# Routed layers of an audio encoder: second layer one tile later, a 64-expert layer's results stored by slot

## The diff under test

Three things are done in `moe`. In the loop of the layers with two matmul layers, the second layer of tile j-1 now follows the first layer of tile j+1 in TensorE's list (`back = 1`; before it was tile j's), VectorE's copy of `yo` moves along with it, and `eh` has three buffers instead of two. The 64-expert layer is called with `late=True`, so its results are stored by slot from ScalarE's list and gathered by token on GpSimd behind the loop, 2 x 22 indirect gathers. In the routing block the logits come ahead of the turning of the rows, the marks are made in K parts, the expert numbers are copied earlier and the first 8 tiles' weights are loaded there; in the last block the bias matmuls come first, into a bank for each group.

```diff
+        wb = sb("wb", [128, UN, WE])
+        def load_weights(sp, j):
+            e = sp.value_load(eid[0:1, j:j + 1], min_val=0, max_val=E - 1)
+            sp.dma_start(wb[:, j % UN, :], w_dram[ds(e, 1), :, :].rearrange("o p n -> p (o n)")).then_inc(w_loaded[j % UN], 16)
...
@@ routing block
+                sp.wait_ge(eid_ready, 1)
+                for j in range(UN):
+                    load_weights(sp, j)
...
-                    turn(g)
                 if code is not None:
                     pe.wait_ge(r_kept, NRC)
                 for t in range(NTT):
                     last = logits(t)
                 last.then_inc(logits_ready, 1)
+                for g in range(NG):
+                    turn(g)
...
@@ loop, TensorE
-                for j in range(NTILE):
+                for j in range(NTILE + back):
                     if j + 2 < NTILE:
                         turn(j + 2)
                     if F and j + 1 < NTILE:
                         first_layer(j + 1)
-                    second_layer(j)
+                    if j >= back:
+                        second_layer(j - back)
...
@@ loop, VectorE
-                for j in range(NTILE):
+                for j in range(NTILE + back):
                     if j + 2 < NTILE:
                         turn(j + 2)
-                    keep(j)
+                    if j >= back:
+                        keep(j - back)
...
@@ loop, ScalarE
                 def hidden(j):
                     act.wait_ge(up, j + 1)
-                    if j >= 2:
-                        act.wait_ge(down, j - 1)
+                    if j >= 3:
+                        act.wait_ge(down, j - 2)
...
                 for j in range(NTILE):
                     if F:
                         hidden(j)
...
                     if late:
                         act.wait_ge(y_ready, j + 1)
                         act.dma_start(ys[j * ST:(j + 1) * ST, :], yo[:, j % UN, :]).then_inc(given[j % UN][0], 16)
...
@@ last block, GpSimd
                         for t in range(t0, t1):
-                            pool.indirect_dma_start(gk[:, 0, t, :], None, ys,
-                                                    bass.IndirectOffsetOnAxis(ap=place[:, t:t + 1], axis=0)).then_inc(loaded[g], 16)
+                            for b in range(t, KB, NTT):
+                                pool.indirect_dma_start(gk[:, b // NTT, t, :], None, ys,
+                                                        bass.IndirectOffsetOnAxis(ap=place[:, b:b + 1], axis=0)).then_inc(loaded[g], 16)
...
@@ silu_ffn
-                shared=(ws, c[:, 4:6], c[:, 6:7], total, DSH), beside=RecurTaps(nc, c1, taps))
+                shared=(ws, c[:, 4:6], c[:, 6:7], total, DSH), beside=RecurTaps(nc, c1, taps), late=True)
```

More of the change, by code:

```diff
@@ L1710, in moe @@
         cT = sb("cT", [E, NT])
+        wb = sb("wb", [128, UN, WE])
+        w_loaded = ctx.enter_context(stage(nc, " ".join(f"w_loaded{j}" for j in range(UN))))
+        def load_weights(sp, j):
+            e = sp.value_load(eid[0:1, j:j + 1], min_val=0, max_val=E - 1)
+            sp.dma_start(wb[:, j % UN, :], w_dram[ds(e, 1), :, :].rearrange("o p n -> p (o n)")).then_inc(w_loaded[j % UN], 16)
         with ExitStack() as c1:
@@ L1750, in moe @@
                 stage(nc, "r_ready r_kept rows_turned rows_kept rows_stored logits_ready up h_ready down base_kept b2_ready"))
-            (dc, exp_ready, exped, combined, counted, e_ready, e_turned, r_marked, t_marked, p_marked, b_marked, inverted) = c1.enter_context(
-                stage(nc, "dve_chain exp_ready exped combined counted e_ready e_turned r_marked t_marked p_marked b_marked inverted"))
+            (dc, exp_ready, exped, combined, counted, e_ready, e_turned, eid_ready, r_marked, t_marked, p_marked, b_marked,
+             inverted) = c1.enter_context(
+                stage(nc, "dve_chain exp_ready exped combined counted e_ready e_turned eid_ready r_marked t_marked p_marked b_marked inverted"))
             block = c1.enter_context(nc.Block())
@@ L1824, in _ @@
                 nc.tensor.transpose(P[0:1, 1, 0:TT], ef[:, :], cst["ident"][0:TT, 0:TT]).then_inc(e_turned, 1)
-                pe.wait_ge(r_marked, 1)
-                pe.wait_ge(p_marked, 1)
-                pe.wait_ge(b_marked, 1)
                 for b in range(KB):
+                    if b % NTT == 0:
+                        pe.wait_ge(r_marked, b // NTT + 1)
+                        pe.wait_ge(p_marked, b // NTT + 1)
+                        pe.wait_ge(b_marked, b // NTT + 1)
                     last = nc.tensor.matmul(P[:, 0, 0:2 * NTILE], ohr[:, b, :], planes[:, b, :, :].rearrange("p c n -> p (c n)"),
@@ L1872, in _ @@
                 nc.scalar.activation(t, t, ACT.Exp).then_inc(exped, 1)
-                act.wait_ge(t_marked, 1)
-                nc.scalar.activation(planes[:, :, 0, :], oht[:, :, :], ACT.Copy, scale=index[:, 1:2]).then_inc(p_marked, 1)
+                for k in range(K):
+                    at = slice(k * NTT, (k + 1) * NTT)
+                    act.wait_ge(t_marked, k + 1)
+                    nc.scalar.activation(planes[:, at, 0, :], oht[:, at, :], ACT.Copy, scale=index[:, 1:2]).then_inc(p_marked, 1)
             @block.vector
@@ L1941, in _ @@
                     link(v.tensor_reduce(slot[:, k, :], cb_[:, :, :], AX.X, ALU.add))
+                    if k == 0:
+                        dve.wait_ge(e_turned, 1)
+                        v.tensor_copy(eid[:, :], P[0:1, 1, 0:NTILE]).then_inc(eid_ready, 1)
                 link(v.tensor_copy(si[:, 0, :], slot[:, :, :].rearrange("p k t -> p (k t)")))
@@ L1947, in _ @@
                 link(v.tensor_copy(sf[:, :, :], si[:, 1:3, :]))
[L1948 to L1954, removed]
+                for k in range(K):
+                    at = slice(k * NTT, (k + 1) * NTT)
+                    by_tile, by_row = [TT, NTT, NTILE], [TT, NTT, ST]
+                    v.tensor_tensor(oht[:, at, :], iota16[:, 0:NTILE].unsqueeze(1).broadcast_to(by_tile),
+                                    sf[:, 1, at].unsqueeze(2).broadcast_to(by_tile), ALU.is_equal).then_inc(t_marked, 1)
+                    v.tensor_tensor(ohr[:, at, :], iota16[:, 0:ST].unsqueeze(1).broadcast_to(by_row),
+                                    sf[:, 0, at].unsqueeze(2).broadcast_to(by_row), ALU.is_equal).then_inc(r_marked, 1)
+                    dve.wait_ge(t_marked, k + 1)
+                    v.tensor_tensor(planes[:, at, 1, :], oht[:, at, :], iota16[:, at].unsqueeze(2).broadcast_to(by_tile),
+                                    ALU.mult).then_inc(b_marked, 1)
                 share = [gate[0][:, :] if capacity is None else keepg[:, 0, :], gate[1][:, :] if K == 2 else None]
@@ L1959, in _ @@
                     link(v.tensor_tensor(wg[:, :, :], wg[:, :, :], cb_[:, :, :], ALU.add))
-                dve.wait_ge(e_turned, 1)
-                link(v.tensor_copy(eid[:, :], P[0:1, 1, 0:NTILE]))
                 dve.wait_ge(inverted, 1)
@@ L1980, in moe @@
         with ExitStack() as c1:
-            wb = sbuf(nc, c1, "wb", [128, UN, WE])
             xi = sbuf(nc, c1, "xi", [ST, UN, D])
             xT = sbuf(nc, c1, "xT", [D, UN, ST])
-            eh = sbuf(nc, c1, "eh", [128, 2, max(FC, 1), ST])
+            eh = sbuf(nc, c1, "eh", [128, 3, max(FC, 1), ST])
+            back = 1 if F else 0
             yo = sbuf(nc, c1, "yo", [ST, UN, D])
@@ L1993, in moe @@
                 stage(nc, "turned xT_ready up h_ready down y_ready shares_turned shares_kept"))
-            w_loaded = c1.enter_context(stage(nc, " ".join(f"w_loaded{j}" for j in range(UN))))
             taken = [(s.sem, s.n) for s in x_in]
@@ L2006, in _ @@
             def _(sp):
-                for j in range(NTILE):
[L2008 to L2011, removed]
+                for j in range(UN, NTILE):
+                    sp.wait_ge(down, j - UN + 1)
+                    load_weights(sp, j)
             @block.gpsimd
@@ L2058, in second_layer @@
                         for f in range(FC):
-                            last = nc.tensor.matmul(po[:, j % 2, 0:D], eh[:, j % 2, f, :], wb[:, j % UN, F + f * D:F + (f + 1) * D],
+                            last = nc.tensor.matmul(po[:, j % 2, 0:D], eh[:, j % 3, f, :], wb[:, j % UN, F + f * D:F + (f + 1) * D],
                                                     start=(f == 0), stop=(f == FC - 1))
@@ L2075, in _ @@
                         first_layer(j + 1)
-                    second_layer(j)
-                    if 1 <= j <= NG:
-                        turn_shares(j - 1)
-                    if beside is not None:
+                    if j >= back:
+                        second_layer(j - back)
+                    if j % 2 and j // 2 < NG:
+                        turn_shares(j // 2)
+                    if beside is not None and j < NTILE:
                         beside.pe(pe, j)
@@ L2108, in hidden @@
                     act.wait_ge(up, j + 1)
-                    if j >= 2:
-                        act.wait_ge(down, j - 1)
```

(27 more changed lines are left out.)

## The computation

```python
h = _ln(x, ln1_g, ln1_b).reshape(T, D)            # T 2112, D 128
r = h @ Wr
probs = jax.nn.softmax(r @ codebook.T / TEMP, axis=-1)
vals, idx = jax.lax.top_k(probs, K)               # E 64, K 2
w = vals / jnp.sum(vals, axis=-1, keepdims=True)
combine = jnp.zeros((T, E), x.dtype).at[jnp.arange(T)[:, None], idx].set(w)
eh = jax.nn.silu(jnp.einsum('td,edf->tef', h, W1) + b1)   # DFF 512
eo = jnp.einsum('tef,efd->ted', eh, W2) + b2
moe = jnp.einsum('te,ted->td', combine, eo)
shared = (jax.nn.silu(h @ Ws1 + bs1) @ Ws2 + bs2) * SHARED_SCALE
```

## Baseline

| what | value |
|---|---|
| median of 3 runs | 2531.86 us (2531.6 to 2537.14) |
| the profiled execution's own time | 2532.74 us |
| its span in the trace | 2530.6 us |
| PE / DVE / ACT / POOL busy over the span | 77% / 69% / 48% / 47% |
| first gather to last copy of `yo`, 64-expert loop | 1273.4 to 1523.4 us |
| 1400 to 1500 us (in that loop) | PE busy 78.76 us, ACT 43.34 us, POOL 76.22 us, clock 0.98, DMA share 0.89 |
| 850 to 870 us (Mamba stage) | PE busy 11.48 of 20 us, clock 1.00 |
| 985 to 1005 us (switch layer's loop) | PE busy 12.71 of 20 us, clock 0.50 |
| one group of 8 first-layer weight loads | 1.82 us at 1281.31 (lower clock), 0.97 us at 1507 (clock 1.00) |
| last copy of `yo` to last add, 64-expert layer | 1523.4 to 1559.9 us |
| last copy of `yo` to first gather, switch layer | 1014.3 to 1018.1 us |

### Its profile

One profiled execution on the slowest core, in us unless ns is written; L12 is line 12 of the kernel. 1 busy time (PEld: TensorE's weight loads), 2 busy tenths in 40 slices (PEclk: granted clock), 3 DMA queues, 4 the chain that ended last, 5 costly groups with the idle time before them and its releaser, 6 DMA issues. The chain is left out here.

```text
span 2530.6 us, 51868 instructions
## 1 busy us (share of the span) xinstructions
PE 1954.4 (77%) x20124; PEld 1412.1 (56%) x20124; DVE 1752.2 (69%) x2625; ACT 1216.0 (48%) x2708; POOL 1187.7 (47%) x942
## 2 busy tenths in 40 slices
PE   4789888888887754577377785776676699999997
PEld 2344444444433333354377773565563488888886
DVE  1599999999999925382944423355345598888886
ACT  2776777777775430134244441414253244444443
POOL 0477777777777704300067770005200065555554
PEclk8889999899998965576689996887785699999999
DMA  2444444344454305101088881026200000000000
GB/s 67 129 127 141 127 145 132 119 134 135 127 141 128 93 27 97 27 1 32 0 250 259 260 227 49 1 85 214 58 9 1 4 3 4 4 3 4 4 4 20
DMA packets 88924, 214.65 MB, mean 85 GB/s; under 512 B 16217, under 2 KB 39075, under 8 KB 88171
## 3 DMA queue, kind: packets, MB, share of 16 engines
q1 hardware_dynamic: 74235, 185.91, 24.2%
q0 software_dynamic: 9408, 18.93, 3.8%
q10 hardware_dynamic: 5040, 6.52, 0.8%
HBM read 196.21 MB, written 15.10 MB: 84 GB/s over the span
## 5 line engine op out<-in xcount | busy, mean ns | idle before, releaser
L874 POOL TENSOR_TENSOR dBu<-du,Bs 128x858 f32<-128x858 f32 (+1 forms) x240 | 588.3, 2453 | 228.6 <-DVE hst L798 101.1
L395 PE MATMUL py<-hst,ident 128*128 128x429 f32 (+1 forms) x960 | 418.9, 568 | 93.7 <-DVE hst L808 93.2
L798 DVE TENSOR_TENSOR_SCAN hst<-dA,dBu 128x858 f32<-128x858 f32 (+1 forms) x240 | 458.7, 1911 | 22.6 <-ACT dA L690 21.7
L2019 POOL DMA_INDIRECT xi<-token_rows,take x152 | 148.2, 975 | 563.2 <-POOLq L90 517.8
L690 ACT ACTIVATE dA<-dt,negA 128x416 f32<-128x416 f32 (+1 forms) x480 | 269.6, 596 | 182.6 <-DVE hst L798 181.4
L395 PEld LDWEIGHTS py<-hst,ident 128*128 128x128 f32 x960 | 186.0, 205 | 293.0 <-DVE hst L808 165.1
L808 DVE TENSOR_TENSOR hst<-hst,Cs 128x858 f32<-128x858 f32 (+1 forms) x240 | 247.5, 1031 | 0.0
L2452 PE MATMUL pg<-hs,wh 128*128 128x68 f16 x6144 | 214.5, 195 | 18.9 <-DVE hs L2527 18.9
L2485 ACT ACTIVATE z<-pg,scale 128x136 f32<-128x136 f32 (+2 forms) x512 | 205.8, 484 | 27.9 <-PE pg L2452 26.6
L2452 PEld LDWEIGHTS pg<-hs,wh 128*128 128x128 f16 x6144 | 200.1, 98 | 28.6 <-DVE hs L2527 28.6
L2452 PE MATMUL pg<-xm,wi 128*128 128x68 f16 x6144 | 215.2, 195 | 0.0
(11 more groups left out here) (425 smaller groups left out, 3530.7 us busy)
## 6 DMA issues: line engine op xcount, KB each, us to landing
wb<-sf_w SPq DMA_DIRECT2D x96, 514.0 KB, 5.7
Bs<-bc_rows SPq DMA_DIRECT2D x96, 429.0 KB, 4.7
Cs<-bc_rows SPq DMA_DIRECT2D x96, 429.0 KB, 3.5
wb<-gf_w SPq DMA_DIRECT2D x24, 514.0 KB, 4.8
Bs<-bc_rows SPq DMA_DIRECT2D x24, 396.0 KB, 4.9
Cs<-bc_rows SPq DMA_DIRECT2D x24, 396.0 KB, 4.3
token_rows<-rows SPq DMA_DIRECT2D x15, 192.0 KB, 2.2
gk<-expert_rows SPq DMA_DIRECT2D x15, 192.0 KB, 3.9
```

The source lines that it names most:

```text
L395: return nc.tensor.matmul(out, weight, moving, **kw)
L798: v.tensor_tensor_scan(hst[:, g % HR, 0:2 * n], dA[:, g % 2, 0:2 * n], dBu[:, g % 2, 0:2 * n], 0.0, ALU.mult, ALU.add).then_inc(h_ready, 1)
L874: g_.tensor_tensor(dBu[:, g % 2, 0:2 * n].rearrange("p (a n) -> p a n", a=2), du[:, j % 2, :, 0:n], Bs[:, q % NBS, k % BG, 0:n].unsqueeze( ...
L2019: pool.indirect_dma_start(xi[:, j % UN, :], None, xs, bass.IndirectOffsetOnAxis(ap=take[:, j:j + 1], axis=0)).then_inc(taken[j % UN][0], 16)
```

## Timing with the edit

Slower: a run takes 10.2% more time than it did.

The changed kernel takes 2794.01 us (median of 8 runs, 2786.11 to 2799.16), the kernel before 2533.23 us beside it (8 runs). The ratio is 1.1024, 95% interval 1.1009 to 1.104: 10% slower. The profiled execution took 2793.7 us, its span is 2791.7 us.

The account below looks back on a forecast made before the run. GpSimd's gather and scatter bound the old loop at 2.55 us a tile; the change makes each tile a closed round. At full clock 2532 + 150 + 26 - 25 = 2683 us; with full clock for most of the loop 2705, range 2665 to 2830.

Parts of the forecast that it names:

- one closed round of each tile: 64-expert loop: ScalarE's wait for each tile's `yo` chains the tiles; 96 rounds take 394 us, about 150 more than before.
- The length of a round: 64-expert loop: activation, both layers, copy, store issue and handovers sum to 4.1 us at full clock, 5.9 at 0.50.
- The part of the later second layer: 64-expert loop: TensorE puts tile j+2's first layer ahead of tile j's second, so every tile becomes one closed round.
- the clock term: TensorE in the 64-expert loop: full clock for most of it, 2705 us against 2683 at full clock, 2857 at 0.50 throughout.
- The gathers behind the loop: Behind the 64-expert loop: 44 gathers replace plain loads, 62 us against 36.5, 26 more.
- What the routing blocks give back: Three layers' routing blocks: about 25 us saved by later row turning, overlapped second marks and early weights.
- The other side: 64-expert loop: ScalarE's wait hidden, TensorE's pace near 2.25 us a tile, 35 us less, about 2498; chance of faster 0.05.

## Looking back

### Why the kernel got slower, and where the prediction missed

**The main cause is one wait in ScalarE's list.** With the late path (results stored by slot, from ScalarE's list), ScalarE waits for the copied result of tile j, issues its store, and only then starts the activation of tile j+1. With that store moved two tiles back, and nothing else, the changed kernel took 2502.69 us instead of 2794.01: 291 us less, and the loop over the 64-expert layer's tiles 217.6 us instead of 511.7. The prediction said that the wait makes one closed round of each tile (activation, first layer, second layer, copy, store, and back to ScalarE). These members are there in the order forecast, and the activation's idle time is ended by the copy of `yo` in 95 cases (391.0 us).

**The length of a round** was forecast as 4.1 us at the full clock and 5.9 at half. The trace shows 4.04 at the least and 5.83 on its upper plateau. With six more matmuls for each tile, whose result nothing reads, the granted clock was 1.00, the mean was 4.08 us and the loop 400.3 us, against 394 forecast; the whole kernel took 2685.09 us, against 2683 forecast for the full clock.

**The part of the later second layer** was told too strongly: the prediction said that with it "every tile becomes one closed round". With the second layer back in its old place and the wait kept, the activation still waited for each copy, a round was 3.21 us and the kernel took 2602.77 us. So the wait alone closes the ring, and the later second layer lengthens it. Of the 291 us, 100 are the wait with the second layer in its old place (2602.8 less 2502.7), 82 the longer ring at the full clock (2685.1 less 2602.8), and 109 the clock, which was 1.00 in the shorter ring and 0.64 in the longer. The 100 hold if the later second layer is worth nothing once the store is moved, which was not tried. With the results scattered as before the change, the later second layer changed nothing in the loop: copies 2.50 us apart against 2.48.

**The step that failed is the clock term.** The prediction said "I expect the full clock for most of the loop" and took 22 us for it. It had two rows to go by, a Mamba stretch with TensorE busy for 57% at clock 1.00 and the switch layer's loop with 64% at 0.50, and followed the first. In the loop the granted clock was 0.64: 90 of the 95 distances between copies were over 4.5 us, 5.27 in the mean instead of 4.1. The run with six more matmuls for each tile measures the cost: 109 us, 2794.0 less 2685.1. The forecast of 2705 missed by 89 us, and 87 of them are this term, though the range up to 2830 had allowed for it. The busy share did not tell the cases apart: the changed loop shows 65% busy at 0.64, the loop with the second layer in its old place 67% at 1.00, with the same work of TensorE for a tile. Part of the 65% is matmuls made long by the lower clock.

In neighbouring rounds of the changed kernel's trace the same eight weight loads take 1.78 us in one and 0.97 us in the next, as the granted clock goes from 0.5 to 1.00; TensorE's idle time ahead of either group is 1.9 us. The Trainium skill, page "TensorE: Matmul & The Clock Gate", section "A second HAM failure mode: psum-queue depth-cycling", tells of a kernel in which short idle times between groups of matmuls made the clock go back and forth between its two levels. This case's trace agrees, with those numbers.

**The gathers behind the loop** were forecast as 62 us against 36.5. Measured were 60.3: 44 gathers, 1.22 us apart, are 53 of them.

**What the routing blocks give back** was an estimate of 25 us. The traces show 14.6 up to the first gather of the 64-expert loop and 9.8 behind its last add, 24.4 together, but that the sum fits is in part luck. The stretches that end with the three layers' routing blocks are only 5.0, 6.6 and 1.1 us shorter, 12.7 together. The early weights show as well: first gather to first copy takes 3.1 us less in the 8-expert layer, and 3.0 less in the 64-expert loop, where it is part of the loop's difference. The rest is in the last blocks of the switch and 8-expert layers (3.3 and 8.1 us shorter), which the estimate did not name, and the stages behind them took 2.8 us longer. Such small differences are rough: in the traces of five kernels with the same code up to there, the first of these stretches is 1.8 to 6.7 us shorter than before. With the 64-expert layer's results scattered as before the kernel took 2501.47 us, 1.4% under the kernel before; that layer's last block gave 5.6 us of that. Which of the edits in the routing block is worth how much was not tried.

**The other side**, a loop at TensorE's pace of 2.25 us and 2498 us in all, did not come; but it is what the kernel does with the store two tiles later: 2.17 us a tile, 2502.69 us. Even then storing by slot wins nothing: the loop is 30.6 us shorter than with the scatter (217.6 against 248.2) and the last block 30.5 us longer (61.3 against 30.8). The gathers moved out of the loop come back behind it, where nothing hides them.

The Trainium skill, page "DMA: Bandwidth & Descriptors", section "Issuing engines are not separate DMA queues", says that issuing DMAs from several engines only saves the time to initiate them, usually small beside the DMA itself. This case's trace agrees: the issue took 0.33 us on ScalarE, and 1.5 us passed from issue to landing. What cost was the semaphore wait ahead of the issue, which shows in the activation's row and in no DMA row.

### What to carry to other kernels

An engine that both computes and issues DMAs should not wait for the result of the tile it has just worked on: put the store further back in its list (two tiles here), so that the wait is over when the engine comes to it. When the order of a software pipeline is changed, go round each ring of waits and add up its members; a stage moved later may be free in one variant and lengthen a ring in another (from 3.21 to 4.08 us a round at the full clock, and to 5.27 as the clock fell: 191 us here). If the forecast leaves TensorE idle in every round, price both clock levels, and test it with matmuls that nothing reads in the idle time.

### What the runs showed of the hardware

Adding work made a kernel faster: 582 more matmul calls took it from 2794.0 to 2685.1 us, as the granted clock went from 0.64 to 1.00. Without them the clock did not settle on either level: from the fourth distance between copies to the 93rd, longer and shorter ones alternated between 4.57 and 5.99 us.

Plain stores were read back sooner than scattered ones. In the kernel before, the first read-back started 11.1 us after the last copy of `yo` (1523.44 to 1534.53), and 11.1 us again in the changed kernel with scattered results; with plain stores from ScalarE it was 2.6 us (1770.55 to 1773.14), and 2.6 to 3.1 in the three other kernels with such stores. Before, then in the changed kernel:

```profile
1523.71 0.97 POOL L2024 DMA_INDIRECT expert_rows<-yo,give  x1 [0.41 <-DVE yo L2094]
1534.53 5.49 SPq L2154 DMA_DIRECT2D gk<-expert_rows  x12
...
1770.58 0.33 ACTq L2147 DMA_DIRECT2D expert_rows<-yo  x1
...
1773.14 0.91 POOL L2168 DMA_INDIRECT gk<-expert_rows,place  x1 [62.76 <-ACTq L2149]
```

GpSimd was not behind with its scatters: the last was issued 0.27 us after the last copy. The plain stores' issue-to-landing time was 1.5 us in the median; that of the scatters is not in the trace, so where the other time goes is not shown.

With the store two tiles later the DMA engines show a share of 1.01 at 301 GB/s between 1300 and 1450 us while TensorE is 92% busy: a further gain in TensorE's order there would meet the DMA traffic, most of which is the weights (88 loads of 514 KB in this loop, 8 more ahead of it).
